# Graph attention over sorted edges: one node range per pair for the first 140 pairs, edge blocks loaded for two pairs at a time

**Profile.** The page is one execution under the profiler, slowest core; times in us unless marked ns, Lnnn a source line. Parts: engine busy times, 40 slices in busy tenths (PEclk is TensorE's granted clock), DMA queues, the critical chain, the costliest instruction groups (busy, mean ns, idle before and its releaser), DMA issues. The chain is left out here.

```text
span 2489.6 us, 40995 instructions
## 1 busy us (share of the span) xinstructions
PE 1723.0 (69%) x10469; PEld 1585.3 (64%) x10469; DVE 1751.9 (70%) x3119; ACT 1140.6 (46%) x3611; POOL 1494.0 (60%) x1586
## 2 busy tenths in 40 slices
PE   7577777767767666667777667766776777666664
PEld 5466666766666666666676566766666666666653
DVE  6466666666667666676777777777777777777785
ACT  0134444344444444444544544455455455555556
POOL 0466666666666666666666666666666666666641
PEclk9788887888888888888777898788878888888885
DMA  9666666666666665666566656666666666666651
GB/s 306 222 181 187 202 203 199 193 198 205 192 179 182 187 182 175 188 182 188 177 186 188 185 178 191 186 192 183 184 190 189 192 187 186 195 187 192 191 153 46
DMA packets 298194, 467.49 MB, mean 188 GB/s; under 512 B 49766, under 2 KB 192826, under 8 KB 297862
## 3 DMA queue, kind: packets, MB, share of 16 engines
q1 hardware_dynamic: 222552, 259.24, 33.4%
q0 software_dynamic: 75408, 205.58, 28.8%
HBM read 413.96 MB, written 50.66 MB: 187 GB/s over the span
## 5 line engine op out<-in xcount | busy, mean ns | idle before, releaser
L744 POOL DMA_INDIRECT kv<-kv_tab,src_all x1498 | 1418.3, 947 | 726.1 <-issue 415.5
L969 PE MATMUL sum_ps<-wv,hot_en 128*128 128x136 f32 x3136 | 626.3, 348 | 335.9 <-issue 310.1
L969 PEld LDWEIGHTS sum_ps<-wv,hot_en 128*128 128x128 f32 x3136 | 543.0, 247 | 392.0 <-issue 385.4
L1437 DVE TENSOR_TENSOR kve<-kv,e_ps 128x768 f32<-128x768 f32 (+1 forms) x392 | 419.1, 1082 | 286.3 <-issue 281.5
L853 PE MATMUL e_ps<-we,ea 128*128 128x128 f32 x3136 | 531.6, 339 | 57.8 <-issue 45.1
L853 PEld LDWEIGHTS e_ps<-we,ea 128*128 128x128 f32 x3136 | 519.1, 256 | 71.9 <-issue 62.2
L1095 ACT ACTIVATE dist_en<-iota_n,neg_rel 128x128 bf16<-128x128 f32 x1568 | 497.8, 392 | 43.9 <-issue 43.9
L866 PE MATMUL q_ps<-q_win,hot_ne 128*128 128x128 f32 x3136 | 418.7, 290 | 66.7 <-DMA q_win<-q_tab 49.7
L866 PEld LDWEIGHTS q_ps<-q_win,hot_ne 128*128 128x128 f32 x3136 | 395.4, 205 | 83.7 <-DMA q_win<-q_tab 64.1
L1496 DVE TENSOR_TENSOR hot_ne<-row_b,wt_ps 128x1024 f32<-128x1024 bf16 x196 | 239.0, 1219 | 170.6 <-DMA row_b<-rel_row 120.9
L1119 ACT ACTIVATE wt_ps<-logit,used_b 128x64 f32<-128x64 f32 x196 | 61.6, 315 | 646.0 <-issue 619.2
(11 more groups left out here) (144 smaller groups left out, 1117.9 us busy)
## 6 DMA issues: line engine op xcount, KB each, us to landing
ea<-eaT SPq DMA_DIRECT2D x196, 512.0 KB
row_b<-rel_row SPq DMA_DIRECT2D x196, 256.0 KB
q_win<-q_tab SPq DMA_DIRECT2D x392, 64.0 KB
kv<-kv_tab,src_all POOLq DMA_INDIRECT x1498
sum_tab<-sums SPq DMA_DIRECT2D x391, 59.5 KB
kv_tab<-tab_buf SPq DMA_DIRECT2D x33, 384.0 KB, 3.7
logit<-sum_tab SPq DMA_DIRECT2D x49, 136.0 KB
xt_buf<-xT SPq DMA_DIRECT2D x33, 192.0 KB, 4.3
```

What stands on the lines that cost most here:

```text
L744: pool.indirect_dma_start(out=head_rows(q) if u == t == 0 else kv[:, s, t, :], out_offset=None, in_=kv_tab[:, :], in_offset=bass.IndirectO ...
L969: mm = pe.matmul(sum_ps[u][:, 0:AC], hot_en[:, s, t, :], wv[:, s, t, :], start=(t == 0), stop=(t == TILES_G - 1))
L1437: dve.tensor_tensor(kve[:, s, a:TILES_G, :, :], kv[:, s, a:TILES_G, :].rearrange("p t (a c) -> p t a c", a=2), e4[:, a:TILES_G, :, :].to_b ...
```

**Starting point.**

| what | value |
|---|---|
| median of 3 runs | 2494.67 us (2491.61 to 2495.41) |
| profiled execution | 2491.35 us, span 2489.6 us |
| busy TensorE, VectorE, ScalarE, GpSimd | 69%, 70%, 46%, 60% |
| mean granted TensorE clock | 0.819 |
| DMA | 467.49 MB, mean 188 GB/s |
| first gather starts | 79.93 us |
| last gather starts | 2400.61 us |
| 200 to 2300 us: gathers busy | 1357 + 59 gathers, 1284.4 + 55.7 us |
| 200 to 2300 us: VectorE busy per 400 us | 259.46 us in 200:600, 303.73 us in 1800:2200 |

**Task.**

```python
q = (x @ Wq + bq); k = (x @ Wk + bk); v = (x @ Wv + bv)      # per node, H=8, D=16
e = edge_attr @ We                                          # per edge
k_e = k[src] + e
v_e = v[src] + e
alpha = einsum('ehd,ehd->eh', q[dst], k_e) / sqrt(D)
m = segment_max(alpha, dst); a = exp(alpha - m[dst])
attn = a / segment_sum(a, dst)[dst]
out = segment_sum(attn[:, :, None] * v_e, dst)
x_r = x @ Wskip + bskip
beta = sigmoid(concat([out, x_r, out - x_r]) @ Wbeta)
out = layernorm(beta * x_r + (1 - beta) * out) * gamma + beta_ln
x = layernorm(x + (x + relu(out)))
```

**Change tried.** For the first 140 pairs both groups of a pair share the window of the first: one query load, one sum over all eight tiles in one bank, one eviction and one store. The other 56 pairs keep two windows. There are then 252 windows in place of 392, and the shared rows are laid out as 126 partitions of 2 in place of 98 of 4, which leaves one extra output unit in place of two. The edge block and the row of relative numbers come in one DMA for two pairs (1 MB and 512 KB); the second edge buffer is the table stage's own. Queries' products for a pair are one VectorE operation over two PSUM banks. A node number is read once and kept in a register until the store. The gathers and their waits are not touched.

```diff
+WIDE = 140
+WINDOWS = WIDE + 2 * (PAIRS - WIDE)
+FK = 2
+FP = WINDOWS // FK
-ALL_UNITS = UNITS + 2
+ALL_UNITS = UNITS + FK // 2
+def parts(q):
+    return 1 if q < WIDE else 2
+def before(q):
+    return min(q, WIDE) + 2 * max(0, q - WIDE)
...
-        q_ps = [ps(f"q_ps{u}", [P, 512]) for u in range(2)]
+        q_all = ps("q_all", [P, 1024])
+        q_ps = [q_all[:, 512 * u:512 * (u + 1)] for u in range(2)]
...
+            def load_edges(b):
+                if b >= 2:
+                    sp.wait_ge(e_ok, 4 * b - 4)
+                sp.dma_start(ea_blocks[b % 2], eaT[:, 2 * b * PAIR:2 * (b + 1) * PAIR]).then_inc(ea_ld[b % 2], 16)
...
             def load_queries(q):
-                nodes = [window(2 * q + u) for u in range(2)]
+                for u in range(parts(q)):
+                    nodes[2 * q + u] = window(2 * q + u)
                 if q >= 2:
                     sp.wait_ge(q_ok, 2 * q - 2)
-                    sp.sem_inc(store_free, 1)
-                for u in range(2):
+                for u in range(parts(q)):
...
-            def store(g):
-                w0 = window(g)
+            def store(q, u):
+                w = before(q) + u
+                w0 = nodes.pop(2 * q + u)
...
+                    for t in range(TILES_G):
+                        mm = pe.matmul(sum_ps[1 if wide else u][:, 0:AC], hot_en[:, 2 * par + u, t, :], wv[:, 2 * par + u, t, :],
+                                       start=(t == 0 and not (wide and u)), stop=(t == TILES_G - 1 and not (wide and u == 0)))
...
                 def fix_sums():
                     for k in range(FK):
                         for m in range(FK):
-                            mm = pe.matmul(q_ps[k // 2][0:FP, (k % 2) * AC:(k % 2 + 1) * AC], alike[:, m, k:GROUPS:FK],
+                            mm = pe.matmul(q_ps[k // 2][0:FP, (k % 2) * AC:(k % 2 + 1) * AC], alike[:, m, k:WINDOWS:FK],
...
+            def products(q, par):
+                dve.wait_ge(q_ok, 2 * q + 2)
+                dve.wait_ge(kve_ok, kve_count(2 * q + 1))
+                if q:
+                    dve.wait_ge(logit_ok, 2 * q)
+                dve.tensor_tensor(prod[:, :, :].rearrange("p u (t c) -> p (u t) c", c=C),
+                                  q_all[:, :].rearrange("p (t c) -> p t c", c=C),
+                                  kve[:, s:s + 2, :, 0, :].rearrange("p s t c -> p (s t) c"), ALU.mult).then_inc(prod_ok, 2)
```

More of the change, by code:

```diff
@@ L46 @@
 PAIR = TILES_Q * P
-FP = PAIRS // 2
-FK = GROUPS // FP
+WIDE = 140
+WINDOWS = WIDE + 2 * (PAIRS - WIDE)
+REAL_WINDOWS = WINDOWS - 1
+FK = 2
+FP = WINDOWS // FK
+HALF = PAIRS // 2
+EDGE_ROWS = 9
 BLOCK = 4
@@ L77, with done_by @@
 STEPS = PAIRS + 22
+def parts(q):
+    return 1 if q < WIDE else 2
+def before(q):
+    return min(q, WIDE) + 2 * max(0, q - WIDE)
+def done_by(q, u):
+    return before(q) + min(u + 1, parts(q))
 def plan():
@@ L92, in plan @@
                 p0 += p0 % 2
-            ready.append(min(REAL_GROUPS, 2 * p0 - 8))
+            ready.append(min(REAL_WINDOWS, before(min(p0 - 4, PAIRS))))
         else:
@@ L102, in plan @@
     last = max(max(steps) for steps in at.values())
-    assert last < STEPS and max(ready) == REAL_GROUPS == GROUPS - 1
+    assert last < STEPS and max(ready) == REAL_WINDOWS
     return at, ready
@@ L176, in build @@
         neg_rel = sb("neg_rel", [P, TILES])
[L177 to L180, removed]
+        first = sb("first", [1, WINDOWS])
+        first_b = sb("first_b", [P, WINDOWS])
+        rel_rows = sb("rel_rows", [HALF, 2 * PAIR], BF16)
+        bad = sb("bad", [P, 5])
         bad_all = sb("bad_all", [P, 1])
@@ L206, in build @@
         ends = sb("ends", [P, 2])
[L209 to L212, removed]
+        edge_i = sb("edge_i", [FP, EDGE_ROWS, FK], I32)
+        edge_f = sb("edge_f", [FP, EDGE_ROWS, FK])
+        highs = sb("highs", [HALF, 4])
+        over = sb("over", [HALF, 4])
+        gaps = sb("gaps", [FP, 2, FK])
         unit_end = sb("unit_end", [FP, 1])
@@ L217, in build @@
         pair_id = sb("pair_id", [FP, PAIRS])
[L218 to L223, removed]
+        own = sb("own", [FP, FK, PAIRS])
+        own_junk = sb("own_junk", [FP, FK, PAIRS])
+        alike = sb("alike", [FP, FK, WINDOWS])
+        lower = sb("lower", [FP, FK, WINDOWS])
+        negs = sb("negs", [FP, 2 * FK])
+        scales = sb("scales", [FP, 2 * FK])
         firsts = prod[0:FP, :, :].rearrange("p s e -> p (s e)")[:, 0:FK * AC].rearrange("p (k c) -> p k c", k=FK)
@@ L250, in build @@
         g_put = sb("g_put", [P, 1], I32)
-        dst_rows = logit[0:PAIRS // 2, 0:2 * PAIR].bitcast(I32)
-        dst_rows_f = logit[0:PAIRS // 2, 2 * PAIR:4 * PAIR]
+        dst_rows = logit[0:HALF, 0:2 * PAIR].bitcast(I32)
+        dst_rows_f = logit[0:HALF, 2 * PAIR:4 * PAIR]
+        group_base = edge_f[0:HALF, 5:7, :].rearrange("p a k -> p (a k)")
+        group_next = edge_f[0:HALF, 7:9, :].rearrange("p a k -> p (a k)")
         carve = [0]
@@ L462, in kve_count, with edge_block, block_loads, windows_loaded @@
             return 3 * (g // 2) + 2 + g % 2
+        def edge_block(q):
+            return ea_blocks[q // 2 % 2][:, q % 2 * PAIR:(q % 2 + 1) * PAIR]
+        def block_loads(q):
+            return 16 * (q // 4 + 1)
+        def windows_loaded(q):
+            return 16 * sum(parts(p) for p in range(q % 2, q + 1, 2))
+        def evicted(q, u):
+            return done_by(q, u) if q < PAIRS else WINDOWS
         def real_tiles(g):
@@ L564, in load_queries, with load_rows @@
+            def load_rows(b):
+                if b >= 2:
+                    sp.wait_ge(hotne_ok, 4 * b - 4)
+                sp.dma_start(row_b[:, b % 2, :], rel_row[:, 2 * b * PAIR:2 * (b + 1) * PAIR].to_broadcast([P, 2 * PAIR])
+                             ).then_inc(row_ld[b % 2], 16)
+            nodes = {}
             def load_queries(q):
-                nodes = [window(2 * q + u) for u in range(2)]
+                for u in range(parts(q)):
+                    nodes[2 * q + u] = window(2 * q + u)
@@ L587, in store_first @@
-                sp.dma_start(first_tab[2 * q:2 * q + 2, :].rearrange("(one u) c -> one u c", one=1),
-                             sums[0:1, 2 * par:2 * par + 2, :]).then_inc(rows_st[par], 16)
+                n = parts(q)
+                if q == PAIRS - 1:
+                    sp.wait_ge(sums_ok, WINDOWS)
+                sp.dma_start(first_tab[before(q):before(q) + n, :].rearrange("(one u) c -> one u c", one=1),
+                             sums[0:1, 2 * par:2 * par + n, :]).then_inc(rows_st[par], 16)
@@ L627, in _ @@
                     load_nodes(r)
-                load_row(2)
+                for r in range(TSLOTS):
+                    sp.wait_ge(tab_st[r], 16 * len(range(r, TAB_ROUNDS, TSLOTS)))
+                load_edges(1)
+                load_rows(1)
                 held = []
-                last_loads = {PAIRS + 4: [u for u in range(UNITS) if ready[u] == REAL_GROUPS]}
+                last_loads = {PAIRS + 4: [u for u in range(UNITS) if ready[u] == REAL_WINDOWS]}
                 for q in range(2, STEPS):
-                    if q < PAIRS:
-                        load_edges(q)
+                    if q % 2 and q + 1 < PAIRS:
+                        load_edges((q + 1) // 2)
                     if 4 <= q < PAIRS + 4:
-                        store(2 * q - 8)
+                        store(q - 4, 0)
                     if q - 5 in build:
@@ L643, in _ @@
                         load_nodes(build[q + 1])
-                    if q + 1 < PAIRS:
-                        load_row(q + 1)
+                    if q % 2 and q + 1 < PAIRS:
+                        load_rows((q + 1) // 2)
                     if 4 <= q < PAIRS + 4:
-                        if 2 * q - 7 < REAL_GROUPS:
-                            store(2 * q - 7)
+                        if parts(q - 4) == 2 and q - 4 < PAIRS - 1:
+                            store(q - 4, 1)
                         store_first(q - 4)
@@ L674, in _ @@
                     queries_landed(r)
-                for p in range(2):
-                    sp.wait_ge(ea_ld[p], 16)
-                    sp.wait_ge(row_ld[p], 16)
+                sp.wait_ge(ea_ld[0], 16)
+                sp.wait_ge(row_ld[0], 16)
                 sp.wait_ge(zero_st, 32)
@@ L832, in _ @@
             pe.wait_ge(cast_ok, 1)
-            pe.matmul(max_ps[:, 0:GROUPS], ones_f[:, :], first[:, :], start=True, stop=True).then_inc(first_mm, 1)
+            pe.matmul(max_ps[:, 0:WINDOWS], ones_f[:, :], first[:, :], start=True, stop=True).then_inc(first_mm, 1)
             for r in range(5, TAB_ROUNDS):
@@ L847, in edge_part @@
                 g = 2 * q + u
-                if u == 0:
-                    pe.wait_ge(ea_ld[par], 16 * (i + 1))
+                if u == 0 and q % 2 == 0:
+                    pe.wait_ge(ea_ld[q // 2 % 2], block_loads(q))
                 if not first_use:
@@ L860, in q_spread @@
                 if u == 0:
[L861 to L864, removed]
```

(153 more changed lines are left out.)

105 lines of the change are left out of this document (43 added, 62 removed).

**Outcome.**

| | kernel before | changed kernel |
|---|---|---|
| median of 10 runs | 2493.32 us (2491.48 to 2497.10) | 40594.05 us (40584.71 to 40596.35) |
| ratio to before | | 16.28, 95% interval 16.26 to 16.29 |
| instructions, span of the profiled run | 40995, 2489.6 us | 222561, 40594.6 us |
| mean granted TensorE clock | 0.819 | 0.532 |

What follows compares the result with a forecast made beforehand. GpSimd's gathers were taken to pace the loop, about 11.85 us a pair over 196 pairs, with no loop gain; tail savings of 11 us, less perhaps a microsecond or two in the table stage, gave 2484 us, range 2468 to 2494 us.

Steps and rivals of the forecast that it cites:

- The strongest way to the other side: Large edge and row bursts delay gathers and query loads, VectorE falls behind: 0.1 us a pair, 2505 us; slower given 0.09.
- eight gathers at 1.25 us and a fixed gap: GpSimd in the pair loop: eight periods and 1.85 us of extra gap make about 11.85 us a pair, unchanged.
- the price of GpSimd's own two waits: Gap of 2.1 to 2.3 us before a pair's first gather: GpSimd's own cost, not a wait for another engine.
- I counted nothing for the loop: Pair loop: work taken from sync engine, ScalarE and DMA queues comes off waits that do not pace; no gain.
- the sync engine's relief: Loop loads and stores saved were hidden; if the gap hung on the sync engine, over 300 us, given little chance.
- The tail: After the loop: fewer joining matmuls, one output unit fewer and two scatters fewer save 11 us in sum.
- fewer joining matmuls: Tail, joining the shared rows: 16 pairings become 4, 6.78 us falls to about 1.7 us, saving 5.1 us.
- one unit fewer: Tail: one extra output unit fewer saves about 1.3 us of transposes and waits and some 2 us of VectorE steps.
- two scatters fewer: Very end of the kernel: two scatter periods of 1.27 us go, saving 2.5 us.
- The table stage: Set-up before the loop: its added steps may cost a microsecond or two of the gain.

**Why the prediction was wrong.**

**The main cause: a filler value on the host that the new layout outgrew.** The kernel tests its input before it trusts it. One test asks that the rows an output unit reads are stored by then. It takes, in partition p, the last node of unit p, which is 256 p + 255, and subtracts the entry of `edgeT` for that unit; a result above zero in any partition makes the flag false:

```python
stored = np.full(WINDOWS, 2 * ROWS, np.int32)       # filler: 2 * 12672 = 25344
...
dve.tensor_scalar(unit_end[:, :], part_id[0:FP, :], float(UW), float(UW - 1), ALU.mult, ALU.add)
dve.tensor_tensor(gaps[:, 1, :], unit_end[:, :].to_broadcast([FP, FK]), edge_f[:, 3, :], ALU.subtract)
```

The kernel before had 98 partitions, so its largest unit end was 97 x 256 + 255 = 25087, just under the filler of 25344. The change lays 252 windows out as 126 partitions of 2. From partition 99 on the unit end (25599) is above the filler, up to 32255 in the last one, and the test refuses an input that is perfectly suited. The program then takes the serial path at 24.9 us a tile. With the filler alone raised to 38016 the changed kernel took 2464.6 us; with the filler alone lowered to 12500 the kernel before took 40608 us. These two runs show the cause from both sides.

**The step that failed: that the loop over pairs runs at all.** The prediction summed the loop and the tail and gave no chance to the path beside them. "The strongest way to the other side" was a slowdown to 2505 us from large DMA bursts (2484 us and 0.1 us for each of 196 pairs are 2504 us); the real one was 16 times. The number of partitions was in the diff (98 to 126), and so was the test that is taken over them. I costed the operations of the set-up stage but did not recompute their values.

**The loop: its period stands, the reason I gave for its gap does not.** I took the loop to be paced by eight gathers at 1.25 us and a fixed gap of about 2.2 us before each pair's first, and called the gap the price of GpSimd's own two waits. The period does stand: with half of the edge matmuls gone the gap was still 2.09 us and the time moved by 0.45% only. But the reason falls. A second, always fulfilled wait cost nothing (2492.2 against 2492.1 us), and with the wait for TensorE's `q_ok` taken out the kernel took 2919 us in place of 2492. The gap is a real wait. In the changed kernel with the raised filler VectorE's product, the sync engine's query load and GpSimd's gather, which all wait for the same value of that semaphore, start at 1010.56, 1010.64 and 1010.74 us; TensorE's last slow stretch ends at 1010.39 us, and GpSimd's last gather had ended at 1007.83 + 0.95 = 1008.78 us.

Yet it is not the matmuls themselves that are waited for. The timeline of the kernel before, where a product waits for the queries that TensorE spreads over the edges, and for keys that VectorE adds:

```profile
1009.22 1.95 PE L866 MATMUL q_ps<-q_win,hot_ne 128*128 128x128 f32 x16
...
1013.72 2.08 DVE L1437 TENSOR_TENSOR kve<-kv,e_ps 128x768 f32<-128x768 f32 x2
...
1016.94 1.29 DVE L1449 TENSOR_TENSOR prod<-q_ps,kve 128x512 f32<-128x512 f32 x2 [1.14 <-remote]
1017.27 0.94 POOL L744 DMA_INDIRECT kv<-kv_tab,src_all  x1 [2.14 <-remote]
1017.86 0.72 SPq L570 DMA_DIRECT2D q_win<-q_tab  x2
```

The keys are there at 1015.80 us, and the last query matmul's record ends at 1009.22 + 1.95 = 1011.17 us, but product, gather and query load start only from 1016.94 us on. All 392 ends of query spreading are on record. The trace's record of semaphore updates has TensorE's two increments of `q_ok` at 1016.91 and 1017.01 us. From 200 to 2300 us of this kernel these increments come 1.7 to 2.0 us after the end of the last gather's record (5th to 95th percentile of 352), but anything from 3.2 to 7.6 us after the nearest earlier end of such a matmul's record. So the gap is a wait for an increment that shows only once the run of gathers has stopped, which agrees with the gap that stayed at 2.09 us with fewer matmuls. Late in such a run TensorE also issues single matmuls 0.7 to 1.4 us apart, and it comes out of that 1.6 to 1.7 us after the run stops; with the wait taken out the same order is seen (the run stops at 1010.81, TensorE is fast again at 1012.49 us). That the gathers are what holds back TensorE and its increments is inferred from that order and was not tested by itself; why they would is open.

**I counted nothing for the loop; it gained 19 us where it ran.** Between the first gathers of the first and the last pair the kernel before took (2398.11 - 79.93) / 195 = 11.89 us a pair, the changed one with the raised filler (2380.58 - 81.48) / 195 = 11.79 us. Times 195 that is 19 us. The rows behind it, the kernel before first:

```profile
2398.11 0.95 POOL L744 DMA_INDIRECT kv<-kv_tab,src_all  x1 [2.29 <-remote]
...
81.48 1.30 POOL L782 DMA_INDIRECT kv<-kv_tab,src_all  x1 [24.26 <-DMA kv_tab<-tab_buf]
...
2380.58 0.94 POOL L782 DMA_INDIRECT kv<-kv_tab,src_all  x1 [2.18 <-remote]
```

and GpSimd's waits from 200 to 2300 us (total, times, longest), again the kernel before first:

```profile
POOL kv L744 <- remote: 256.8, 118, 2.3
...
POOL kv_spare L744 <- remote: 128.9, 59, 2.3
...
POOL kv L782 <- remote: 225.2, 110, 2.2
...
POOL kv_spare L782 <- remote: 124.0, 60, 2.2
```

The gap before a pair's first gather shrank from 385.7 / 177 = 2.18 us to 349.2 / 170 = 2.05 us, and that is enough for the 0.1 us. Which of the three parts (one window, larger blocks, one product) shortens it was not separated. What holds is that little of the sync engine's relief shows in the time: half of its edge and row DMAs and 140 of its 391 stores went, for 0.8% of the period.

**The tail: right in kind and near in size.** I had 11 us from fewer joining matmuls, one unit fewer and two scatters fewer. From the start of the last gather to the end it took 2489.6 - 2400.61 = 89.0 us before and 2459.6 - 2383.08 = 76.5 us with the raised filler, 12.5 us less. The joining matmuls went from 6.78 us to 2.02 us, against my 1.7, which is 4.8 us less, and the last two of four scatters are gone, 2.5 us as I had it. The other 5.2 us stand against the 3.3 us that I gave for one output unit fewer. The table stage cost 1.6 us, as allowed for: the first gather starts at 81.48 in place of 79.93 us. 19.1 + 12.5 - 1.6 is the 30.0 us between the two spans.

So the change is worth 27.5 us, 1.1% (2492.2 to 2464.6 us, ratio 0.9889, interval 0.9873 to 0.9906) once the filler is right, two and a half times the 11 us that I gave it, and a loss by a factor of 16 as it stands.

**What to carry to other kernels.**

When a kernel has a guard and a slow path behind it, a change of layout is first checked against the guard: recompute each tested value for the new number of partitions, fillers included, before any duration is added up. A profile with several times the instructions and with counts equal to the number of tiles says that another branch ran; look for the branch in the timeline before comparing stages. A wait that looks like pure cost can be what keeps two engines out of each other's way: test it by adding a fulfilled one and by taking it out, as the two answers differ.

**What the runs showed of the hardware.**

A wait on GpSimd that is already fulfilled showed no cost when one was added to a pair: 193 more instructions, 0.1 us in 2492 us. A record of GpSimd's indirect DMA ends before its data is there: on the serial path the record of the gather of old maxima is 0.95 us long, and the chain has its data landed 2.80 us after its start. The Trainium skill, page "Perfetto Trace Analysis", section "DMA Instruction — SWDGE (GPSIMD)", says that the end of such a record is the end of descriptor generation and not of the data's movement; the trace agrees.

On the serial path TensorE, 21% busy, had a granted clock of 0.5 in every slice, its lower level of 1.2 GHz, and its 16 turning matmuls took 3.79 us, where 16 edge matmuls of the kernel before took 1.95 us at 1219.67 us, with a granted clock of 1.0. The Trainium skill, "TensorE: Matmul & The Clock Gate", Part 1, says that the throttled state is the default and that activity releases it; the trace agrees.

Two things were not expected at all. In the kernel before TensorE's increments of `q_ok` show 1.7 to 2.0 us after the record of GpSimd's last gather of a run, and no matmul that they can belong to has a record that ends less than 3.2 us earlier. And late in such a run TensorE issues single matmuls 0.7 to 1.4 us apart at a granted clock of 1.0 (in the changed kernel with the raised filler, four in the 3.5 us from 1006.89 us). What holds TensorE and its increments there stays open.
